# Sparse attention: the softmax's multiply on POOL, and each engine's order shifted by one step

## The diff under test

DVE keeps the inverse of the sum, but now after the next tile's bias; POOL does the multiply, in place, two steps after the tile's band; turn, copy and product come one step later than before. No buffer changes its size.

```diff
@block.gpsimd
-        for n in range(MTILES):
+        def mask_band(n):
             at_least(pool, biased, n - 2)
             start = start_of(n)
             nc.gpsimd.tensor_tensor(masked_band[:, n % 3, 0:LOCAL], band[:, :], mask[:, start:start + LOCAL], ALU.add)...
+        def normalise(n):
+            u = n % 4
+            pool.wait_ge(inv_done, n + 1)
+            nc.gpsimd.tensor_tensor(probs[:, u, 0:COLS], probs[:, u, 0:COLS],
+                                    row_inv[:, u:u + 1].to_broadcast([ROWS, COLS]), ALU.mult).then_inc(probs_done, 1)
+        for s in range(MTILES + 2):
+            if s < MTILES:
+                mask_band(s)
+            if 0 <= s - 2 < MTILES:
+                normalise(s - 2)
@block.tensor
-        for s in range(MTILES + 3):
+        for s in range(MTILES + 4):
             if s < MTILES:
                 scores(s)
-            if 0 <= s - 2 < MTILES:
-                turn(s - 2)
             if 0 <= s - 3 < MTILES:
-                product(s - 3)
+                turn(s - 3)
+            if 0 <= s - 4 < MTILES:
+                product(s - 4)
@block.scalar
-        for s in range(MTILES + 2):
-            if 0 <= s - 2 < MTILES:
-                copy_turned(s - 2)
+        for s in range(MTILES + 3):
+            if 0 <= s - 3 < MTILES:
+                copy_turned(s - 3)
             if s < MTILES:
                 exponential(s)
@block.vector
-        def normalise(n):
+        def invert(n):
             ...
             nc.vector.reciprocal(row_inv[:, u:u + 1], row_inv[:, u:u + 1]).then_inc(inv_done, 1)
-            dve.wait_ge(inv_done, n + 1)
-            nc.vector.tensor_scalar(probs[:, u, 0:COLS], probs[:, u, 0:COLS], row_inv[:, u:u + 1], None,
-                                    ALU.mult).then_inc(probs_done, 1)
-        for s in range(MTILES + 3):
-            if 0 <= s - 1 < MTILES:
-                normalise(s - 1)
+        for s in range(MTILES + 4):
             if s < MTILES:
                 add_band(s)
-            if 0 <= s - 3 < MTILES:
-                add(s - 3)
+            if 0 <= s - 1 < MTILES:
+                invert(s - 1)
+            if 0 <= s - 4 < MTILES:
+                add(s - 4)
```

More of the change, by code:

```diff
@@ L1465, in _ @@
         pool.wait_ge(mask_out_dve, len(DVE_SPANS) + 4)
-        for n in range(MTILES):
+        def mask_band(n):
             at_least(pool, biased, n - 2)
             start = start_of(n)
-            nc.gpsimd.tensor_tensor(masked_band[:, n % 3, 0:LOCAL], band[:, :], mask[:, start:start + LOCAL], ALU.add)                .then_inc(band_done, 1)
+            nc.gpsimd.tensor_tensor(masked_band[:, n % 3, 0:LOCAL], band[:, :], mask[:, start:start + LOCAL], ALU.add)\
+                .then_inc(band_done, 1)
+        def normalise(n):
[8 more added lines that the diff above has]
+                normalise(s - 2)
     @block.sync
```

## The program it belongs to

```python
local = (j <= i) & (j >= i - WINDOW)
glob = j % STRIDE == 0
first = j < NUM_GLOBAL
mask = (local | glob | first) & spike_bool[None, :]
...
scores = jnp.einsum('bid,bjd->bij', Q, K) * scale
scores = jnp.where(mask[None, :, :], scores, -jnp.inf)
w = jax.nn.softmax(scores, axis=-1)
w = jnp.nan_to_num(w, nan=0.0)
out = jnp.einsum('bij,bjd->bid', w, V)
return out @ Wo + bo
```

## Where the time went without the edit

| what | value |
|---|---|
| time, median of 3 runs | 3235.46 us (3230.98 to 3240.17) |
| profiled execution's own time | 3248.59 us |
| its span | 3246.8 us |
| PE busy | 2870.5 us (88%) |
| DVE busy | 2300.2 us (71%) |
| ACT busy | 1775.2 us (55%) |
| POOL busy | 781.7 us (24%) |
| loop of the 100 tiles, first bias to last | 1478.0 to 1683.4 us |

### Profiler output for the unedited kernel

The page is one execution under the profiler, slowest core; times in us unless marked ns, Lnnn a source line. Parts: engine busy times, 40 slices in busy tenths (PEclk is TensorE's granted clock), DMA queues, the critical chain, the costliest instruction groups (busy, mean ns, idle before and its releaser), DMA issues. The chain is left out here.

```text
span 3246.8 us, 62438 instructions
## 1 busy us (share of the span) xinstructions
PE 2870.5 (88%) x16186; PEld 2062.4 (64%) x16186; DVE 2300.2 (71%) x7026; ACT 1775.2 (55%) x4154; POOL 781.7 (24%) x881
## 2 busy tenths in 40 slices
PE   6799997799999999897888478589999999999887
PEld 4477774355555555456764344388888888798556
DVE  4499995687787868366766524678888788888643
ACT  2499992355555555464447212555545555555474
POOL 5388881023333232213320000200020110200100
PEclk9799999799999999999999798899999999999998
DMA  8622225310100100121100092831322322212101
GB/s 241 182 68 68 67 66 140 96 33 17 32 17 15 33 13 11 39 50 33 35 28 0 27 361 75 279 124 55 90 82 57 102 65 60 77 48 65 26 0 79
DMA packets 285291, 239.96 MB, mean 74 GB/s; under 512 B 55022, under 2 KB 262149, under 8 KB 283266
## 3 DMA queue, kind: packets, MB, share of 16 engines
q1 hardware_dynamic: 280610, 220.74, 22.9%
q0 software_dynamic: 4560, 17.79, 1.9%
HBM read 168.59 MB, written 80.17 MB: 77 GB/s over the span
## 5 line engine op out<-in xcount | busy, mean ns | idle before, releaser
L2363 ACT ACTIVATE self_whole<-self_score_ps,self_shift 128x448 f32<-128x448 f32 (+1 forms) x700 | 445.2, 636 | 417.6 <-PE self_score_ps L2285 396.1
L927 PE MATMUL chan_out_ps<-chan_probs,chan_scaled 128*128 128x448 f32 (+1 forms) x1400 | 651.4, 549 | 10.8 <-ACT chan_part L991 9.6
L2285 PE MATMUL self_score_ps<-self_query_t,self_key_t 128*128 128x448 f32 (+1 forms) x2100 | 555.8, 374 | 36.3 <-DMA self_key_t<-self_zt 35.4
L2304 PE MATMUL self_out_ps<-self_probs,self_key 128*128 128x448 f32 (+1 forms) x2100 | 552.1, 372 | 9.2 <-DVE self_probs L2406 9.0
L948 DVE TENSOR_SCALAR_CACHE_REDUCE chan_probs<-chan_score_ps 128x448 f32<-128x448 f32 (+1 forms) x700 | 427.0, 621 | 160.8 <-PE chan_score_ps L916 145.2
L916 PE MATMUL chan_score_ps<-chan_g_row,chan_f_cols 96*128 96x448 f32 (+1 forms) x700 | 497.6, 718 | 20.4 <-DMA chan_values<-hh_scratch 17.0
L2406 DVE TENSOR_TENSOR self_probs<-self_whole,self_probs 128x448 fp32r<-128x448 f32 (+1 forms) x700 | 452.6, 647 | 23.9
L2285 PEld LDWEIGHTS self_score_ps<-self_query_t,self_key_t 128*128 128x128 f32 x2100 | 396.7, 191 | 88.4 <-issue 50.5
L2304 PEld LDWEIGHTS self_out_ps<-self_probs,self_key 128*128 128x128 f32 (+1 forms) x2100 | 396.3, 190 | 56.2 <-DVE self_probs L2406 10.9
L985 ACT ACTIVATE chan_probs<-chan_probs,chan_neg_max 128x3136 f32<-128x3136 f32 (+1 forms) x100 | 291.0, 2910 | 206.8 <-DVE chan_neg_max L955 206.8
L2404 DVE CAST self_probs<-self_whole 128x448 fp32r<-128x448 f32 (+1 forms) x700 | 292.0, 417 | 149.1 <-ACT self_whole L2363 133.2
(11 more groups left out here) (321 smaller groups left out, 4454.2 us busy)
## 6 DMA issues: line engine op xcount, KB each, us to landing
expert_mlp_w<-in_weight SPq DMA_DIRECT2D x32, 1024.0 KB, 9.6
self_key_t<-self_zt SPq DMA_DIRECT2D x192, 128.0 KB, 2.2
self_key<-self_z SPq DMA_DIRECT2D x192, 128.0 KB
window_values<-window_strip SPq DMA_DIRECT2D x112, 150.0 KB
self_zt<-self_in_zt SPq DMA_DIRECT2D x28, 448.0 KB
self_z<-self_in_z SPq DMA_DIRECT2D x28, 448.0 KB, 3.9
self_query_t<-self_zt SPq DMA_DIRECT2D x28, 448.0 KB, 4.2
window_strip<-window_v POOLq DMA_DIRECT2D x16, 630.0 KB, 7.7
```

Source lines behind the costliest of these rows:

```text
L927: mm = nc.tensor.matmul(out_ps[:, n % 2, 0:CHUNK], scaled[0:rows_of(t), u, m, :], probs[0:rows_of(t), u, m, c * CHUNK:(c + 1) * CHUNK], st ...
L2285: mm = nc.tensor.matmul(score_ps[:, c, 0:CHUNK], key_t[:, u, k, :], query_t[:, q, bass.ds(b % 2 * N + (c0 + c) * CHUNK, CHUNK)], start=(x ...
L2304: mm = nc.tensor.matmul(out_ps[:, c, 0:CHUNK], key[0:rows, u, k, :], probs[0:rows, u, q, c, :], start=(first and x == 0), stop=(last and x ...
L2363: nc.scalar.activation(whole[0:rows, c, :], score_ps[0:rows, c, 0:CHUNK], ACT.Exp, bias=shift[0:rows, 0:1], accum_out=sums[0:rows, u, c:c ...
```

## On the chip

The kernel now needs 1.4% less time.

The changed kernel takes 3192.14 us (median of 6 runs, 3184.66 to 3201.10) against 3234.70 us for the kernel before (median of 6 runs, 3230.29 to 3254.55). The ratio of the runs, which is not quite the quotient of the two medians, is 0.9862, with a 95% interval of 0.9832 to 0.9891, so it is faster, by about 43 us. The forecast was 3211 us, and 3201 to 3224 us its range.

What follows compares the result with a forecast made beforehand. A DVE-ACT ring was taken to set the 2.08 us step, with PE's 1.81 us the next limit; 27 us saved less fill and handovers left some 24 us, from 3235.5 to 3211 us, range 3201 to 3224.

Steps and rivals of the forecast that it cites:

- the ring: Sparse attention loop: bias on DVE, exponential on ACT, inverse and multiply on DVE before the next bias set the 2.08 us period.
- PE as the next limit: Sparse attention loop after the change: PE no longer waits for the multiply, and its own work bounds the tile at 1.81 us.
- POOL's room: Sparse attention loop: mask add 0.73 us plus multiply 0.62 to 0.88 us make 1.35 to 1.61 us a tile, below PE's.
- slowing of POOL to 2.2 us a tile: Strongest adverse case: POOL slows against DVE's traffic or in handovers, kernel takes 3248 us; chance of slower 0.03.
- PE's own work, 1.81 us a tile: Sparse attention loop: PE from the turn's start to the end of the last score matmul, 1581.77 to 1583.58 us.
- the 27 in the sum: Gain over the loop's 100 tiles: 100 x (2.08 - 1.81) = 27 us saved, before fill and handovers.
- what PE's idle time says: Sparse attention loop before the change: PE idle 24.5 us in 92 turns, 0.27 us each, for the multiply's result.
- the multiply's move: Sparse attention loop: the 0.38 us multiply leaves DVE and POOL takes it on, at 0.62 to 0.88 us a tile.
- DVE's work without the multiply: Sparse attention loop after the change: DVE needs about 2.08 - 0.45 - 0.38 = 1.25 us a tile.
- Two microseconds for fill and one or two for handovers: Loss set against the loop's gain: about 2 us for one more step of fill, a microsecond or two for tighter handovers.

## Afterwards

### Why the kernel came out faster than predicted

**The main cause.** The kernel before was held by a ring between DVE and ACT: DVE did not bias the next tile's scores until it had inverted and multiplied the last tile's, for which it had to await ACT's exponential, and that had to await the bias. These are the rows of the ring in the kernel before:

```profile
1581.63 0.47 DVE L1582 CUSTOM_DVE_ANT_0 sparse_probs<-sparse_score_ps,sparse_masked_band 128x308 f32<-128x308 f32 x1
...
1582.15 0.15 DVE L1586 TENSOR_SCALAR sparse_neg_max<-sparse_row_max 128x1 f32<-128x1 f32 x1
...
1582.34 0.55 ACT L1544 ACTIVATE sparse_probs<-sparse_probs,sparse_neg_max 128x308 f32<-128x308 f32 x1 [1.05 <-DVE sparse_neg_max L1586]
...
1583.02 0.15 DVE L1568 TENSOR_SCALAR sparse_row_inv<-sparse_row_sum 128x1 f32<-128x1 f32 x1 [0.45 <-ACT sparse_probs L1544]
...
1583.21 0.17 DVE L1571 RECIPROCAL sparse_row_inv<-sparse_row_inv 128x1 f32<-128x1 f32 x1
...
1583.41 0.38 DVE L1573 TENSOR_SCALAR sparse_probs<-sparse_probs,sparse_row_inv 128x308 f32<-128x308 f32 x1
1583.71 0.47 DVE L1582 CUSTOM_DVE_ANT_0 sparse_probs<-sparse_score_ps,sparse_masked_band 128x308 f32<-128x308 f32 x1
```

From start to start they add up to the whole step: 0.52 + 0.19 + 0.68 + 0.19 + 0.20 + 0.30 = 2.08 us. The shifted order opens the ring, since DVE now biases the next tile while ACT works on the last. With the order alone, turn and product a step later included and the multiply still on DVE, the loop of 100 tiles fell from 205.4 to 161.8 us and the kernel took 3194.9 us, against 3240.9 us for the kernel before in the same runs; the whole change gives a loop of 157.3 us and 3192.1 us, against 3234.7 us. With the whole change PE runs without a pause, at 1.61 us a tile, and sets the step.

**Right: the ring, PE as the next limit, and POOL's room.** The prediction said that the ring sets the step, that PE would be the limit behind it, and that POOL has room for the multiply. All three held. With the two value matmuls of each tile made twice, the changed kernel's step grew from 1.61 to 2.05 us, by all that was added, and its loop from 157.3 to 199.7 us. POOL's multiply takes 0.70 us, inside the estimate of 0.62 to 0.88 us, and its two operations together 1.43 us, inside 1.35 to 1.61 us. No slowing of POOL to 2.2 us a tile, the way to a slower kernel, was seen.

**Wrong: PE's own work, 1.81 us a tile.** This was the term that failed. It was read from the start of the turn, at 1581.77 us, to the end of the row of the last score matmuls, 1583.26 + 0.32 = 1583.58 us. But that is the end of a record, not the time from which PE can take the next instruction. In the changed kernel the next turn starts 0.16 us after the start of the same row (1572.39 and 1572.55 us), which is still 0.32 us long: 0.16 us too much. The rest is that turn to product took 0.38 us in the kernel before, where the turn came after a stop, and 0.34 us in the stream: 1.81 - 0.16 - 0.04 = 1.61 us. So each step had 0.47 us to win and not 0.27 us, which makes 47 us of the 27 in the sum; the 20 us between them are about the whole distance from the forecast of 3211 us to the measured 3192 us. The kernel before with some 0.44 us of PE work added to each tile shows the spare time directly: its step stayed at 2.07 us, where 1.81 + 0.44 = 2.25 us was due.

The overlap could have been read in the trace of the kernel before, from rows that follow each other without a wait:

```profile
1582.15 0.61 PE L1518 MATMUL sparse_out_ps<-sparse_weights_t,sparse_values 128*128 128x128 f32 x4
...
1582.60 0.39 PE L1521 MATMUL sparse_out_ps<-sparse_weights_t,sparse_every_values 128*128 128x128 f32 x2
```

The first is 0.61 us long, but the next starts 0.45 us after it: 0.16 us there too.

The page "Perfetto Trace Analysis" of the Trainium skill says, in its section on the tensor engine's instruction, that the end of a matmul in a profile is estimated from its size and not observed; the trace here agrees, with a record that runs 0.16 us past the start of the next instruction. The page "TensorE: Matmul & The Clock Gate" of the Trainium skill says, in "Step-by-step: what each phase is for", that the drain of a matmul overlaps the fill of the next; the same 0.16 us fits that.

**Wrong in the same way: what PE's idle time says.** The 24.5 us in 92 turns for which PE stood idle, 0.27 us each, are as much as the sum let each step win. That idle time is counted from the end of the record ahead, so it is short by the part of that record in which PE could already have started something. The weight loads of the turn (PEld) stood idle longer in the same stretch:

```profile
PEld sparse_turned_ps L1508 <- DVE sparse_probs L1573: 36.2, 92, 0.6
```

These 0.39 us each were nearer to the 0.47 us, and would have given 39 us.

**Not needed for the most part: the multiply's move.** The prediction took both halves of the change for the gain. Either half alone shortens the step: the move alone (with turn and product a step later, as in the whole change) to 1.76 us, with 3217.2 us for the kernel, because the ring stays and only loses the multiply; the order alone to 1.64 us, because DVE then has 1.64 us of work in unbroken sequence. The two do not add. With the order shifted, the move brings the step from DVE's 1.64 to PE's 1.61 us, 4.5 us in the loop of the profiled executions; the medians of 3194.9 and 3192.1 us are too close to tell apart. DVE's work without the multiply was forecast at 1.25 us; from its starts after the change it is 1.61 - 0.25 of idle time = 1.36 us, of which some 0.08 us is the tail of the add's record (0.35 us long, and 0.27 us from its start to the next with the order alone, where nothing is awaited), which leaves 1.28 us.

**Given back: next to nothing.** Two microseconds for fill and one or two for handovers were set aside. From the first bias to the last are 99 steps, 159 us at 1.61 us, and the loop takes 157.3 us: the first three steps, in which PE has scores and little else, take 1.28 us each. What lies behind the last bias, where the added step runs out, was 0.7 us longer than before.

Turn and product come one step later in every kernel that has either half of the change, and this delay was not tried alone; how much of the gain needs it stays open.

### What to carry to other kernels

Where engines work on tiles in a loop, add up the distances of the starts around a closed chain of waits: where they give the period, as 0.52 + 0.19 + 0.68 + 0.19 + 0.18 = 1.76 us did here, the order of the instructions on one engine is the limit, and issuing the next tile's first step ahead of the last tile's second step may be worth more than moving work to an idle engine. To find what an engine could do at best, read its work from start to start in a stretch in which it does not wait; the end of a matmul's record, here 0.16 us past the start of the next, overstates the work and hides spare time. To see how much is spare, add a known piece of work: it costs nothing as long as it fits in the spare time, and shows in full where the engine is the limit.

### What the runs showed of the hardware

DVE's multiply of 128 x 308 took 379 to 382 ns in the kernel before, where in the step shown above POOL stands idle beside it:

```profile
L1573 DVE TENSOR_SCALAR sparse_probs<-sparse_probs,sparse_row_inv x100: 379/381/382, 1479.8 to 1685.2; 128x308 f32<-128x308 f32 x100
```

With the order alone its median was 501 ns, and each of those read in the timeline starts while POOL adds the mask; the last tiles, when POOL was done, took 0.38 us again:

```profile
1632.74 0.38 DVE L1583 TENSOR_SCALAR sparse_probs<-sparse_probs,sparse_row_inv 128x308 f32<-128x308 f32 x1
1633.03 0.34 DVE L1604 SCALAR_TENSOR_TENSOR resid<-sparse_out_ps,sparse_bo,resid 128x128 f32<-128x128 f32 x1
```

Here the next instruction starts 0.29 us after the multiply, and 0.41 us (1571.88 to 1572.29) beside POOL's add. DVE's biases beside POOL's work stayed at 474 ns after the change, and POOL's own add of 256 columns at 728 ns against 730. So of the operations compared it is this one that loses 0.12 us next to POOL. ACT's exponential cannot be what costs it, since it runs beside the multiply of the last tiles too (1632.48 to 1633.03 us), where that took 0.38 us. That POOL is the cause is read from the times only, and no run separates it.
